# Low-digit one-hots of a rank pass: one broadcast compare per block, or one scalar compare per column

## The edit

The one compare for a whole block, with both operands broadcast, becomes one compare for each column, whose second operand is a scalar of each partition. The scalar is the f32 copy of the low digits, which now lives with the tiles that last through both passes; the bf16 copy is no longer made. Both passes call the function.

```diff
-        self.lo_hot, self.lo_b = sb("lo_hot", [P, 2, BLK, P], BF16), sb("lo_b", [P, RC], BF16)
+        self.lo_hot, self.lo_f = sb("lo_hot", [P, 2, BLK, P], BF16), sb("lo_f", [P, RC])
...
 def lo_one_hots(e, b, r, blk):
 
     n, c0 = columns_of(blk), blk * BLK
-    return e.tensor_tensor(r.lo_hot[:, blk % 2, 0:n, :], b.iota_b[:, :].unsqueeze(1).to_broadcast([P, n, P]),
-                           r.lo_b[:, c0:c0 + n].unsqueeze(2).to_broadcast([P, n, P]), ALU.is_equal)
+    for k in range(n):
+        last = e.tensor_scalar(r.lo_hot[:, blk % 2, k, :], b.iota_b[:, :], r.lo_f[:, c0 + k:c0 + k + 1], None, ALU.is_equal)
+    return last
...
-        hi_b, lo_f, fb = sb("hi_b", [P, RC], BF16), sb("lo_f", [P, RC]), sb("fb", [P, RC])
+        hi_b, fb, lo_f = sb("hi_b", [P, RC], BF16), sb("fb", [P, RC]), r.lo_f
...
-            e.tensor_copy(r.lo_b[:, :], lo_i[:, :])
             e.tensor_copy(lo_f[:, :], lo_i[:, :])
```

## The program it belongs to

```python
agg = jax.ops.segment_sum(messages, dst, num_segments=n_nodes)   # layer 0; the others likewise
...
edge_index = jnp.stack([src, dst])
x = _layernorm(x + _L0_gnn_ref(x, edge_index, edge_type_16, ...), axis=-1)
x = _layernorm(x + _L1_gnn_ref(x, ..., node_type_4, edge_type_8, src, dst), axis=-1)
x = _layernorm(x + _L2_gnn_ref(x, edge_index, ...), axis=-1)
x = _layernorm(x + _L3_gnn_ref(x, L3_gnn_weight, src, dst, edge_type_8, edge_weight), axis=-1)
```

## The kernel as it stood

| what | before |
|---|---|
| median of 3 runs | 4003.2 us (4003.18 to 4011.18) |
| the profiled execution, its own time | 4000.97 us |
| its span in the profile | 3999.2 us |
| busy: VectorE (DVE) | 2681.5 us, 67% |
| busy: GpSimd (POOL) | 2209.4 us, 55% |
| busy: TensorE (PE) | 2941.8 us, 74% |
| first and last scatter (line 634) | 101.3 and 632.7 us |
| first gather of layer 0 (line 1117) | 649.7 us |

### Its profile

One profiled execution on the slowest core, in us unless ns is written; L12 is line 12 of the kernel. 1 busy time (PEld: TensorE's weight loads), 2 busy tenths in 40 slices (PEclk: granted clock), 3 DMA queues, 4 the chain that ended last, 5 costly groups with the idle time before them and its releaser, 6 DMA issues. The chain is left out here.

```text
span 3999.2 us, 58885 instructions
## 1 busy us (share of the span) xinstructions
PE 2941.8 (74%) x14713; PEld 1829.2 (46%) x14713; DVE 2681.5 (67%) x7573; ACT 1757.0 (44%) x5626; POOL 2209.4 (55%) x2237
## 2 busy tenths in 40 slices
PE   2453004999998699488888879688888888888784
PEld 1422002555556455255555557466666654333331
DVE  9888104999984455488888854488888865444444
ACT  0011002555553244277767731277677755233332
POOL 0777776777763442456656500466566500777773
PEclk9976556999999799788878889799899999555655
DMA  4334104777770288866666611577667715333333
GB/s 142 119 114 127 52 3 141 237 239 239 237 214 7 85 277 329 289 189 189 189 182 188 179 42 60 175 211 193 187 192 198 173 65 231 93 103 102 103 101 78
DMA packets 249678, 627.35 MB, mean 157 GB/s; under 512 B 64455, under 2 KB 113298, under 8 KB 242194
## 3 DMA queue, kind: packets, MB, share of 16 engines
q0 software_dynamic: 140432, 454.83, 39.3%
q1 hardware_dynamic: 108930, 168.78, 12.9%
HBM read 500.75 MB, written 122.68 MB: 156 GB/s over the span
## 5 line engine op out<-in xcount | busy, mean ns | idle before, releaser
L1785 POOL DMA_INDIRECT a_rows<-table,met x568 | 552.0, 972 | 601.4 <-POOLq L2885 246.1
L3209 POOL DMA_INDIRECT rows_in<-table,met x416 | 415.4, 998 | 341.5 <-SPq L3263 215.1
L3232 PE MATMUL ps<-rows_in,hot_w 128*128 128x256 f32 x832 | 455.5, 661 | 103.5 <-ACT hot_w L3221 51.1
L1117 POOL DMA_INDIRECT rows_in<-table,met x416 | 412.0, 990 | 142.3 <-issue 83.8
L634 POOL DMA_INDIRECT records<-rec,rows x391 | 413.6, 1058 | 134.7 <-issue 118.6
L3260 DVE TENSOR_TENSOR acc<-acc,ps 128x256 f32 x416 | 175.3, 421 | 307.8 <-PE ps L3232 302.5
L3232 PEld LDWEIGHTS ps<-rows_in,hot_w 128*128 128x128 f32 x832 | 202.8, 297 | 356.3 <-issue 184.3
L2245 PE MATMUL ps<-a_rows,a_hot 128*128 128x260 f32 x1136 | 337.8, 426 | 18.1 <-DVE acc L2251 10.4
L1785 POOL DMA_INDIRECT xs<-table,met x264 | 256.1, 970 | 153.1 <-PE ps L2161 57.9
L1136 ACT ACTIVATE z<-z 128x512 f32<-128x512 f32 x208 | 131.1, 630 | 470.1 <-DVE z L1244 470.1
L2251 DVE TENSOR_TENSOR acc<-acc,ps 128x520 f32 x416 | 287.6, 691 | 72.8 <-PE ps L2245 52.6
(11 more groups left out here) (457 smaller groups left out, 6284.1 us busy)
## 6 DMA issues: line engine op xcount, KB each, us to landing
a_dst_row<-slot_rows SPq DMA_DIRECT2D x104, 256.0 KB, 3.8
table<-stage SPq DMA_DIRECT2D x25, 1024.0 KB, 3.9
dst_row<-slot_rows SPq DMA_DIRECT2D x52, 256.0 KB
rows_in<-table,met POOLq DMA_INDIRECT x832, 3.6
by_dst<-lo_rows SPq DMA_DIRECT2D x24, 512.0 KB, 4.7
by_dst<-dst_rows SPq DMA_DIRECT2D x24, 512.0 KB, 5.7
a_rows<-table,met POOLq DMA_INDIRECT x568, 3.8
table<-stage SPq DMA_DIRECT2D x25, 260.0 KB, 2.0
```

The lines of the kernel that those rows point to most:

```text
L1117: e.indirect_dma_start(self.rows[:, n % self.RING, 0:2 * D], None, self.table, bass.IndirectOffsetOnAxis(ap=self.b.met[:, n, R_SRC:R_SRC + ...
L1785: e.indirect_dma_start(self.row(n, 0, self.width), None, self.table, bass.IndirectOffsetOnAxis(ap=b.met[:, n, self.word:self.word + 1], ax ...
L3209: e.indirect_dma_start(self.rows[:, n % self.RING, :], None, self.table, bass.IndirectOffsetOnAxis(ap=self.b.met[:, n, R_REL:R_REL + 1], a ...
L3232: e.matmul(b.ps[:, n % self.BANKS, 0:D], self.hot_w[:, n % GRP_H, :], self.rows[:, n % self.RING, :], start=True, stop=True).then_inc(self ...
```

## Measured

The kernel needs nearly the same time, 0.33% less.

| what | before | after |
|---|---|---|
| median of 42 runs each | 4003.27 us (3986.97 to 4019.04) | 3989.64 us (3974.98 to 4004.53) |
| ratio, 95% interval | | 0.9967 [0.9959, 0.9975] |
| the profiled execution, its own time | 4000.97 us | 3996.89 us |
| its span in the profile | 3999.2 us | 3995.1 us |
| first and last scatter start | 101.3 and 632.7 us | 111.0 and 622.9 us |

The median fell by 13.6 us. The profiled pair differs by only 4.1 us, within the spread of single runs; the sort is read from the traces, the whole from the medians.

A forecast was written before the change was run, and what follows sets the result against it. VectorE was taken to bound the counting pass, GpSimd's scatters the ranking pass. Counting pass -11 us, first ranking block and dropped copy -0.8 us, scatters -13 us: about -25 us, 3978 us, range 3958 to 3994 us.

The forecast's parts named there:

- The bounds: Whole sort: VectorE bounds the counting pass, GpSimd's 391 scatters the ranking pass; VectorE's time in later ranking blocks is free.
- The price of a column: One 128-element column compare on VectorE: about 0.11 us, estimated as 0.04 us of data plus about 0.07 us fixed.
- the counting term: Counting pass: falls from 54 us of block compares to 43 us for 391 column compares, -11 us.
- the fixed cost of 0.07 us: Each column compare on VectorE: 0.14 us between f32 compare starts less some 0.07 us of data.
- The scatter term: Ranking pass: short compares let GpSimd in between, taking 13 us off the scatters' lengthening, -13 us.
- The sum: Whole kernel: counting pass, first ranking block with dropped copy, and scatters together give about -25 us, 3978 us.
- The way to slower: Column compares miss the fast rate (0.20 us each), counting pass +24 us, GpSimd held as before: 4028 us; slower 0.06.

## Looking back

### Why the prediction was partly right

The main cause of the measured gain: the scatters that end the sort got 19.6 us shorter, because the compare that runs beside them now reads one tensor from SBUF, the on-chip memory, instead of two, in short pieces. A slower counting pass took half of it back.

**The bounds were right.** The prediction held that VectorE bounds the counting pass, GpSimd's scatters the ranking pass, and that VectorE's time in the later ranking blocks is free. With column compares in the ranking pass alone VectorE worked longer on each block, and yet the last scatter started 23.1 us earlier (609.6 us against 632.7) and the kernel took 0.9955 [0.9936, 0.9973] of the time before.

**The price of a column was wrong, and with it the sign of the counting term.** The prediction took 0.11 us a column and -11 us for the pass. A column costs 0.163 us, so 391 of them take 64 us where the block compares took 54 us: +10 us. With the column form in the counting pass alone the first scatter came 9.7 us later and the kernel took 1.0032 [1.0012, 1.0051] of the time before. The failed step is the fixed cost of 0.07 us: it was read from two compares with an immediate, and the column compare has a scalar of each partition. Side by side, 32 compares with such a scalar started 0.167 us apart and 32 with an immediate 0.106 us, 0.060 us of difference at either size and type. The row that had the right number was the same block's 2048-element compare with a per-partition scalar: it yields to its successor after 0.66 us, and at 0.26 ns an element (128 more elements cost 0.033 us in the side-by-side rows) 0.53 us is data and 0.13 us the fixed cost. The prediction put all 0.66 us down to the data.

**The scatter term was right in kind, too small in size, and its reason was not enough.** It was to be -13 us and was -19.6 us. The prediction gave the block compare perhaps 20 us of the scatters' lengthening and took 13 of them back; in the trace before, all 23 scatters that started during a block compare were held, for 24.6 us in all over the undisturbed 0.97 us each, and ended 0.83 to 0.85 us after it (the prediction read 0.9). The reason given was that short instructions let GpSimd in between. Cutting the tensor-tensor compare into 16 short ones made the scatters longer on average, 1114 ns against 1058: in 23 of the 25 blocks one was held to the end of the run or beyond, 2.92 us instead of 0.97 for instance, though scatters that started early in a run passed. Adding a second SBUF tensor to the scalar compares brought the mean back to 1106 ns; 16 extra one-tensor compares back to back left it at 994 ns. The Trainium skill, "SBUF — State Buffer", section "Who interferes with whom", says that a VectorE instruction with two inputs in SBUF contends with a GpSimd instruction that reads SBUF. The traces agree, with these four means, but for one kind of instruction: the accumulating ones that fill the rest of a block also read two tensors from SBUF, and scatters that meet them take at most 1.10 us. That it is the scatter's read of its indices that waits is inferred, not shown. Nor is slowness alone the cause: a reduction of 0.99 us that reads one SBUF tensor left all 21 scatters that started during it at 0.97 us or less.

**A long one-tensor compare holds a scatter too.** A fast compare with a per-partition scalar, 0.75 us over 2048 elements, does hold a scatter until it ends (1.41 us instead of 0.97, in the changed kernel too). The same section of the Trainium skill says that a scalar compare in its two-port modes contends with GpSimd as well; the 1.41 us agree. So short pieces help the one-tensor form, while cutting the two-tensor form gained nothing.

**The sum.** Predicted about -25 us; on the path up to layer 0 it was +9.7 - 19.6 = -9.9 us, and the median moved by -13.6 us, with an interval of about -10 to -16 us. The range, 3958 to 3994 us, held the 3989.6 us, because two errors of opposite sign (+21 us and -7 us) partly cancelled, and that was luck: with the error in the counting pass alone the sum would have been 3999 us, outside the range. The way to slower had the sign of the counting term, but by a wrong mechanism: the fast rate was there.

**What stays open.** Single traces do not carry the shift through to the end: in the profiled pair 10.1 us at the first gather were 4.1 us at the end. A later stage whose code is the same, from the last gather of layer 0 to the first of layer 1, took 451 us before and 463 us with the ranking pass alone changed, with TensorE's granted clock at 0.88 and 0.85 of full speed. Why the clock differed wasn't tested.

### What to carry to other kernels

Before an operation is moved or cut beside a GpSimd stream of indirect transfers, count how many tensors each VectorE instruction reads from SBUF: here the form with one tensor and a per-partition scalar cost VectorE more a block (2.61 us against 2.2) and still saved time, since GpSimd was the bound. Where VectorE itself is the bound, take a small operation's price from a row with the same kind of scalar: at 128 elements the fixed cost is four fifths of it. So a helper shared by two passes may want a different form in each; with the column form in the ranking pass alone the last scatter started at 609.6 us, against 622.9 us with it in both. The times of the whole kernel don't tell the two apart: 0.9955 [0.9936, 0.9973] and 0.9967 [0.9959, 0.9975] of the time before.

### What the runs showed of the hardware

- A per-partition scalar costs 0.060 us an instruction more than an immediate, at 128 and at 256 elements and from bf16 and f32.
- The wait on VectorE spans instructions: a scatter was held over the rest of 16 back-to-back two-tensor compares of 0.20 us each, and ended 0.84 us after the last one. But in two kernels with such runs 14 of 37 and 28 of 51 scatters that started within a run weren't held, nearly all of them early starters (in the first 0.6 us of a run of 3.3 us, in the first 1.8 us of one of 4.3 us). What decides it is open.
- One SBUF tensor read slowly doesn't hold a scatter: 21 scatters that started during a 0.99 us reduction took at most 0.97 us.
- The accumulating three-operand instructions that fill the rest of a ranking block (two tensors from SBUF, each followed by a read of the accumulator) lengthen a scatter by no more than about 0.1 us: scatters beside them take 0.96 to 1.10 us. Why they don't hold it wasn't tested.
